# Local attention: rows out ahead of the values and sums, and the product of values between the last two spreads

## The edit

All three edits move instructions in TensorE's list of `local_layer`; no other engine's list changes, and every wait stays with its instruction. In step 2 the first half of the output product (pairs 0 and 1) moves from behind the values to right behind the turn, and the sums move from in front of the values to behind them. In step 3 the product of values moves from behind the four spreads to between the third and the fourth.

```diff
--- before.py
+++ after.py
@@ -1204,8 +1204,8 @@
                     turn(i - 1)
                 if made and t < 2:
                     proj(g, 3 * t + 2)
-                if made and t == 2:
-                    sums(g)
+                if t == 2 and h >= 1 and j < 0:
+                    project(h - 1, (0, 1))
                 if made and t == KT - 1:
                     turn_norms(g)
                 if t == KT - 1 and h >= 1 and j < 0:
@@ -1219,6 +1219,8 @@
                 if item(i - 1):
                     values(i - 1, 0)
                     values(i - 1, 1)
+                if made and t == 2:
+                    sums(g)
                 if j in WO_AT:
                     project(WO_AT[j], (0, 1, 2, 3))
                 if 0 <= j < B:
@@ -1231,13 +1233,13 @@
                     proj(g, 3 * t + 3)
                 if made and t < 2:
                     proj(g, 3 * t + 4)
-                if t == 2 and h >= 1 and j < 0:
-                    project(h - 1, (0, 1))
                 if made and t == KT - 1:
-                    for pl in range(PH):
+                    for pl in range(PH - 1):
                         spread(g, pl)
                 if made:
                     v_proj(g, t)
+                if made and t == KT - 1:
+                    spread(g, PH - 1)
                 if made and t == KT - 1 and g + 1 < NH:
                     proj(g + 1, 0)
                     proj(g + 1, 1)
```

## The program it belongs to

```python
for i in range(DEPTH):                       # DEPTH = 6
    x = attn_layer(shift_tokens(x), Wqkv[i], q_scale[i], k_scale[i], Wo[i]) + x
    x = ffn_layer(shift_tokens(x), ...) + x

def attn_layer(x, Wqkv, qs, ksc, Wo):
    q, k, v = jnp.split(x @ Wqkv, 3, -1)     # 16 heads each
    q = l2norm(q) * qs
    k = l2norm(k) * ksc
    q = q * cos * scale + rotate_half(q) * sin * scale
    k = k * cos * inv + rotate_half(k) * sin * inv
    out = local_attention(q, k, v)           # own window of 32 and the one before
    return out.reshape(b, n, INNER) @ Wo
```

## Where the time went without the edit

| what | value |
|---|---|
| time, median of 3 | 6035.57 us |
| profiled execution, own time | 6033.39 us |
| its span in the trace | 6031.6 us |
| PE (TensorE) busy | 5122.0 us, 85% |
| ACT (ScalarE) busy | 3776.5 us, 63% |
| DVE (VectorE) busy | 3317.8 us, 55% |
| POOL (GpSimd) busy | 2134.9 us, 35% |
| granted TensorE clock, 2000.0 to 2010.5 us | 1.00 |
| granted TensorE clock, 2010.5 to 2022.4 us | 0.86 |

### Its profile

The page is one execution under the profiler, slowest core; times in us unless marked ns, Lnnn a source line. Parts: engine busy times, 40 slices in busy tenths (PEclk is TensorE's granted clock), DMA queues, the critical chain, the costliest instruction groups (busy, mean ns, idle before and its releaser), DMA issues. The chain is left out here.

```text
span 6031.6 us, 133507 instructions
## 1 busy us (share of the span) xinstructions
PE 5122.0 (85%) x49616; PEld 2615.2 (43%) x49616; DVE 3317.8 (55%) x6356; ACT 3776.5 (63%) x10667; POOL 2134.9 (35%) x1789
## 2 busy tenths in 40 slices
PE   7997999899998999899989999899973189889972
PEld 3223444444443444344444444344431045545562
DVE  4333666466655665566646665566656734434432
ACT  3786788578866877587857787588730045445520
POOL 0112454144424543244414443354400144343304
PEclk8998999999999999999999999899985589988996
DMA  0002333133313333133313332233300100000045
GB/s 21 1 1 89 105 114 123 36 111 108 111 54 99 113 101 99 59 111 108 112 42 108 109 108 79 77 113 108 113 4 1 34 1 2 2 3 1 1 133 48
DMA packets 265398, 416.30 MB, mean 69 GB/s; under 512 B 43602, under 2 KB 87657, under 8 KB 262784
## 3 DMA queue, kind: packets, MB, share of 16 engines
q1 hardware_dynamic: 259920, 399.82, 21.7%
q0 software_dynamic: 4784, 7.45, 1.4%
HBM read 53.12 MB, written 11.53 MB: 11 GB/s over the span
## 5 line engine op out<-in xcount | busy, mean ns | idle before, releaser
L963 ACT ACTIVATE pr<-banks,nm,rnl 128x96 f32<-128x96 f32 x3072 | 1276.0, 442 | 9.7 <-DVE nm L712 3.2
L838 POOL TENSOR_TENSOR pr<-pr,ri 128x768 f32<-128x768 f32 x384 | 564.2, 1469 | 1691.0 <-DVE ri L719 1677.1
L1031 PE MATMUL banks<-xs,wqkv 128*128 128x512 f32 x1536 | 877.9, 668 | 118.6 <-POOL xs L832 78.8
L707 DVE TENSOR_REDUCE banks<-banks 128x8 f32<-128x768 f32 x384 | 371.2, 967 | 662.3 <-PE banks L1098 661.6
L963 ACT ACTIVATION_READ_ACCUMULATOR pr<-banks,nm,rnl 128x1 f32 x3072 | 663.4, 216 | 0.0
L662 DVE TENSOR_TENSOR t<-banks,rot 128x512 f32<-128x512 f32 x768 | 520.2, 677 | 145.1 <-ACT sqs L934 145.0
L848 POOL TENSOR_TENSOR xq<-xcsd,t 128x512 f32<-128x512 f32 x384 | 489.5, 1275 | 156.4 <-DMA t<-t 155.6
L1130 PEld LDWEIGHTS banks<-pt,vb 96*64 96x64 f32 x12288 | 397.2, 140 | 304.4 <-DVE pt L725 201.3
L666 DVE TENSOR_TENSOR xcsd<-banks,rot 128x512 f32<-128x512 f32 x768 | 520.4, 678 | 0.0
L947 ACT ACTIVATE vst<-banks 128x512 f32<-128x512 f32 x384 | 229.3, 597 | 458.9 <-PE banks L1041 449.2
L1283 POOL TENSOR_TENSOR pr<-pr,ri 128x256 f32<-128x256 f32 (+3 forms) x256 | 320.2, 1253 | 515.9 <-DVE ri L1319 515.8
(11 more groups left out here) (306 smaller groups left out, 8554.5 us busy)
## 6 DMA issues: line engine op xcount, KB each, us to landing
t<-t SPq DMA_DIRECT2D x1536, 128.0 KB, 2.1
vb<-vst SPq DMA_DIRECT2D x192, 384.0 KB, 4.3
vb<-vst SPq DMA_DIRECT2D x192, 256.0 KB, 3.6
vb<-vst SPq DMA_DIRECT2D x96, 128.0 KB, 4.8
wqkv<-p_Wqkv SPq DMA_DIRECT2D x7, 1536.0 KB, 8.3
wup<-p_wup SPq DMA_DIRECT2D x16, 512.0 KB, 4.5
rot<-c_rot SPq DMA_DIRECT2D x7, 1024.0 KB, 7.5
vb<-vst SPq DMA_DIRECT2D x96, 64.0 KB, 3.8
```

The source lines that it names most:

```text
L707: dve.tensor_reduce(maxima.rearrange("p (l a) -> p l a", a=2), scored.rearrange("p a (l k) -> p l a k", k=KB), AX.X, ALU.max, negate=True)\
L838: pool.tensor_tensor(probs, probs, m.ri[:, i % 2, :].unsqueeze(2).to_broadcast([P, 2 * PH, KB]), ALU.mult).then_inc(s["norm"], 1)
L963: last = act.activation(m.pr[:, i % 2, pl, a, :], s_ps[:, a, pl * KB:(pl + 1) * KB], ACT.Exp, bias=m.nm[:, i % 2, 2 * pl + a:2 * pl + a + ...
L1031: pe.matmul(ring(g, n), m.wqkv[:, col:col + P], m.xs[:, g // 2 % 2, :], start=True, stop=True)\
```

## Timing with the edit

Slower: a run takes 2.8% more time than it did.

The changed kernel takes 6209.51 us (median of 4 runs, 6203.2 to 6211.26), the kernel before 6035.4 us (4 runs). The ratio is 1.0285, with a 95% interval of 1.0268 to 1.0303: 2.9% slower.

The account below looks back on a forecast made before the run. TensorE was taken to bound the local layers. Per group, 1.96 us plus 0.6 less 0.44, some 2.1 us, made 180 us over 84 groups: 6215 us expected, range 6160 to 6290, slower by over 0.2% at 0.92.

Parts of the forecast that it names:

- The wait for the read: Step 2, TensorE: rows out, now first, wait for VectorE's read of the seventh rotary product; idle 2.45 us against 0.49, 1.96 later.
- ScalarE's root: Step 2: the root waits for the late sums and holds the copy of the values and next turn; 0.6 us more a group.
- The spread: Step 3: the product of values fills the last spread's wait for the scaled key, 39.1 us in all; 0.44 us less each.
- Six groups without rows out: Sums no longer cover the copy of `pt`; about 0.8 us lost each, and the other spreads give as much back.
- The clock: A longer TensorE idle stretch could cost granted clock; no size given, only a wider upper side of the range.
- The other side: Step 2: seventh product mostly read before the turn ends, both waits go, near 5945 us; faster by over 0.2% given 0.05.

## Afterwards

### Why the time came out as it did

The main cause: in step 2 of each group the rows out (the output product with `wo`) were put first behind the turn, and they may write their PSUM bank only when VectorE has read the seventh rotary product from it. That read comes behind the maxima and the copy of the probabilities, and nothing on TensorE covers the time until then. TensorE waited 220.0 us for it, 84 times 2.6 us, where its wait at this place, for the squares, was 0.48 us each. With the sums of the squares put back in front of the rows out and all else as changed, the wait shrank to 0.19 us and the kernel took 5988.4 us, 221 us less than the 6209.5 us of the whole change (0.990 and 1.029 of the kernel before, which took 6048.4 us on the occasion of the first and 6035.4 us on that of the second). With the rows out alone moved to the front, the wait was the same 220.0 us and the kernel took 6311.4 us, 1.043 of the kernel before. At full clock, step 2 became 2.28 us longer in each of 84 groups, 192 us. The granted clock is the second cause: low stretches in step 2 added 77 us, while 52 us of low clock and 29 us of wait left step 3.

The steps of the prediction, one by one:

- **The wait for the read**, reckoned at 2.45 us of idle time where there had been 0.49, so 1.96 us more of step length: right in kind, a little small. The idle time was 2.59 us and step 2 grew by 2.28 us, from 7.93 to 10.21 at full clock. The missing 0.3 us are 0.14 us from the read's end to the first matmul and some 0.17 us that the same pieces take more in the new order (5.88 us from the rows out to the next scores, 5.71 before).
- **ScalarE's root**, said to hold the copy of the product of values and with it the next turn, 0.6 us a group, 50 us in all: wrong. The step that failed is the sum of load, root and copy behind the sums: the table load of 1.28 us did not wait for them. In the trace after it ran right behind the exponentials (at 2054.54 us), the root of 0.69 us alone followed the sums (2057.91), and the copy (2058.93) then waited 0.34 us more for its own product, not for the root. It was done at 2059.53, and the next turn came straight behind the scores at 2059.92. Step 3 at full clock took 9.78 us with the sums starting 7.3 us behind the scores (the whole change), 9.78 with 4.1 us (rows out put back behind the values, 6010.9 us) and 9.80 with 2.2 us (the spread's edit alone, 5931.6 us), so late sums cost nothing there. The Trainium skill, "ScalarE: Activation LUTs", section "What ACT_TABLE_LOAD costs", puts the load at about 1283 ns, and the trace agrees with 1.28 us.
- **The spread**, the last one moved behind the product of values, reckoned as a gain of 0.44 us a group, 37 us: right in sign, with a term left out. Alone it made the kernel 1.9% faster (5931.6 us against 6048.4). The wait of 0.44 us went, but at full clock step 3 became only 0.35 us shorter, 29 us; where the rest of the wait went is open. The larger part was the low clock, which 34 of 84 steps 3 had before (11.66 us against 10.13) and none had with this edit, another 52 us.
- **Six groups without rows out**, 0.8 us each: right, their step 2 went from 6.22 to 7.04 us.
- **The clock**, named only as a reason for a wider upper side: it belonged in the sum. 44 of 84 steps 2 held a stretch at the lower level, 11.96 us against 10.21, 77 us. The Trainium skill, "TensorE: Matmul & The Clock Gate", section "Terms", puts the penalty of a lowered clock at the time at the low level times one minus the share granted. By that, the 3.3 us at the lower level of one such step (a mean of 0.86 over 11.83 us) cost an estimated 1.66 us; the trace agrees with 1.61 us (11.83 against 10.22).
- **The other side**, that the product would mostly be read before the turn was over: it happened in none of the 84 groups.

The total, 6215 us against 6209.5 measured, was closer than its terms, and that was luck. The false term of the root (+50 us) stood in for the clock in step 2 (+77) and the missing 0.3 us (+27), and the spread's low-clock part (-52) took back about the difference.

### What to carry to other kernels

Before a piece of work is moved forward on an in-order engine, find the last read of the buffer that it writes, and ask which piece ran while that read was still going on: here it was the sums, and moving them behind the wait lengthened the step at full clock by just their 1.85 us (10.21 against 8.36). Test the parts of a change apart: a gain of 1.9% lay hidden in one that lost 2.9%. And where short waits stand close together in the sum of a TensorE-bound loop, count the steps with a lowered clock before and after: in step 3 they were worth 52 us against 29 for the wait itself, in step 2 they put 77 us on top of 192.

### What the runs showed of the hardware

The low clock moved with small changes of order. A stretch of the kernel before in which it fell, by engine (columns as above):

```profile
2017.70:2021.30 3.60, 3.56 (x5) 1.40 (x6) 1.75 (x4) 1.08 (x2) 1.47 (x1) 0.59 0.01 2
```

TensorE was busy for 3.56 of these 3.60 us, with a mean granted clock of 0.59. What it did ahead of them was to wait 0.35 us for the parts and 0.44 us for the key. Taking the second wait away by the place of one product (5931.6 us with nothing else changed) rid all 84 groups of low clock in step 3. With this edit and the rows out first behind the sums, 1 of 84 had it. In step 2, low clock was seen in 0 of 84 groups with a first wait of 0.48 us (the kernel before, the spread edit alone, and the sums put back in front of the rows out), in 2 with one of 1.31 us, in 44 with one of 2.59 us, and in 76 with that same wait when the last spread's wait stood in step 3 as well; in this last kernel the sums also stood in front of the values, so the spread's wait is not shown to be the reason. Each of these counts is of one execution. That waits and low clock go together is what the runs show; why the same step has it in one group and not in the next is left open, as no run varied the wait alone at a fixed length of the rest.
